# Low-rank feed-forward on one core: ranks of two token tiles turned by one matmul, four result banks, result written over x

## The chip, the core and the metric

The kernel runs on one core of a Trainium2 chip. The metric is the device time of one execution in microseconds (us), lower is better. An execution's time includes what lies around the span of its instructions.

## What is computed

For eight sequences of 256 tokens of width D = 256 the program computes a feed-forward block with low-rank corrections and adds it to x. One correction is common to all sequences, the other belongs to an expert that is chosen per sequence (`expert_ids`, eight experts). F is 1024, each correction has rank 16, ALPHA is 2. Everything is float32.

```python
hidden_i = einsum('bsd,fd->bsf', x, wi)
hidden_i += ALPHA * einsum('bsr,fr->bsf', einsum('bsd,rd->bsr', x, common_wi_a), common_wi_b)
hidden_i += expert_lora(x, expert_ids, experts_wi_a, experts_wi_b)      # 2 * (x A^T) B^T of the sequence's expert
hidden_i = relu(hidden_i)
hidden_o = einsum('bsf,df->bsd', hidden_i, wo)
hidden_o += ALPHA * einsum('bsr,dr->bsd', einsum('bsf,rf->bsr', hidden_i, common_wo_a), common_wo_b)
hidden_o += expert_lora(hidden_i, expert_ids, experts_wo_a, experts_wo_b)
return x + hidden_o
```

## The kernel before

**Steps and stages.** Two sequences (512 tokens, four tiles of 128) make a step; there are four steps, q = 0 to 3. Each step has an up stage (hidden from x) and a down stage (result from hidden). The stages run in the order up 0, up 1, down 0, up 2, down 1, up 3, down 2, down 3. Every engine has its own instruction stream, written out by hand in this order, and the streams meet at counting semaphores only: an engine that waits holds everything behind it in its stream.

**Precision.** Each factor is split into a rounded part (HI) and the remainder (LO) in a type that TensorE multiplies at full rate. A main product is HI x HI + HI x LO + LO x HI, three matmuls; in the low-rank products the parts are stacked along the contraction instead.

**Up stage.** `ranks_in` (L605) multiplies x with the A records of the step's two experts into the bank `bank_low`; it needs `a_stack`, which GpSimd makes from the loaded records in `split_a` (L245). ScalarE and VectorE split the ranks (`ranks_in_hi`, `ranks_in_lo`). For each of eight column tiles m, `up_main` (L569) issues six matmuls of 512 columns and `up_lora` (L595) two of 256. ScalarE takes the relu (`hidden_hi`, L361), VectorE the remainder (`hidden_lo`, L466); after that the PSUM bank is free. From step 2 on, the column tiles go round four banks `bank_h`.

**Down stage.** For each of four token tiles t:
- `down_main` (L637): 24 matmuls of 272 columns into a result bank; 256 columns are the result, 16 the ranks of the expert's correction. The common correction has been folded into wo beforehand (`wo_product`, L623).
- `ranks_hi` (ScalarE, L371) writes the rounded ranks, in four copies; `ranks_lo` (VectorE, L487) the remainders, in two: 96 columns in all.
- `turn` (TensorE, L659): one matmul with the unit matrix transposes these 96 columns of 128 tokens into 96 rows, in a free corner of the same bank.
- `turned_out` (ScalarE, L380) copies them to SBUF (`rank_stack`).
- `fin` (TensorE, L667): one matmul of 256 columns with `bo_stack`, the expert's B of the down stage, adds the correction to the result. B is held as blocks of 32 rows of which 16 are zero.
- `add` (VectorE, L494) adds x (`x_nat`) and writes `o_sb`; `store` (SyncE, L185) sends the tile out.

Three result banks `bank_o` are used in turn (`g % NO`, g the running number of the tile).

**Order on TensorE.** `down` (L716) puts the turn of tile t - 1 in the middle of the main matmuls of tile t and its fin behind them, so each chain from ranks to fin has 12 main matmuls of cover before the turn and 12 after it. The turn and fin of tile 3 come later: in down 0 and 1 the turn stands behind `ranks_in` of step q + 2, and the fin behind the second column tile of that up stage (L712); for step 2 they stand in down 3, and those of step 3 are last of all.

**Order on ScalarE and VectorE in a down stage** (L417, L541). ScalarE: ranks_hi of tile 0, `split_x_hi` of the first half of x for step q + 2, turned_out of tile 0, `split_x_hi` of the second half, then ranks_hi and turned_out of tiles 1 to 3. VectorE: ranks_lo of tile 0, `split_x_lo` of both halves, then add of tile t - 1 and ranks_lo of tile t in turn. Down 2 and 3 have no x to split.

**Order on SyncE** (L221). The queue of transfers for step q: `load_b(q + 3)`, the store of tile 0, `load_x(q + 3)`, from q = 1 on `load_a(q + 2)` and `load_bo(q + 2)`, the stores of tiles 1 to 3, `load_x_nat(q + 2)`. What is for steps 0 to 2 (and x_nat for 0 and 1) is loaded ahead of this loop. So in q = 1 the A records of step 3 are loaded behind the store of tile 0 of step 1:

```python
store(q, 0)
if q + 3 < STEPS:
    load_x(q + 3)
if 1 <= q and q + 2 < STEPS:
    for b in range(PAIR):
        load_a(q + 2, b)
    load_bo(q + 2)
```

**Order on GpSimd** (L290). Before down 0: the splits for steps 0 and 1, `split_bo` for both, `split_a(2)`, `split_b_lo(2, ...)`; then `copy_ao(1, ...)`, which brings the down stage's A of step 1 in as main tiles of down 0 end, `split_bo(2)`, `split_b_lo(3, ...)`, `split_a(3)`, and so on.

## Time and profile before

| | us |
|---|---|
| median of three runs | 123.06 |
| lowest, highest | 122.58, 123.3 |
| the profiled execution | 122.64 |
| its span (first to last instruction) | 120.9 |

TensorE is busy for 113.3 us of the span, VectorE for 53.5, ScalarE for 45.4 and GpSimd for 41.2. In a row of the timeline or of a group, L654 is a line of the kernel; PE is TensorE's matmuls, PEld its weight loads, DVE VectorE, ACT ScalarE, POOL GpSimd, SPq SyncE's queue. `out<-in` are the program's names without buffer numbers, then the shapes, and "x36" counts the instructions merged in the row. A number in square brackets is idle time ahead of the instruction and what ended it. The profile models the ends of matmuls, which overlap: the distance from one row's start to the next one's is what a piece takes in the stream. L654 is `down_main`, L664 `turn`, L673 `fin`, L618 `ranks_in`, L567 `up_main`, L601 `up_lora`, L502 `add`, L377 `ranks_hi`, L385 `turned_out`; L442 is a helper for all remainders with a scale, told apart by the tile.

### The profile page before, as it was taken

The page shows a single profiled execution, that of the slowest core. Times are in us where ns is not written, and L with a number is a line of the kernel's source. Part 1 is how long each engine was busy: PE and PEld are TensorE (multiplying, and loading weights), DVE is VectorE, ACT ScalarE, POOL GpSimd, SP SyncE. Part 2 cuts the span into 40 slices and gives each one's busy share as a digit, 9 for nine tenths or more (in the row PEclk, how much of TensorE's full clock was granted, in tenths as well). Part 3 has the DMA queues.
Part 4 walks back from the last instruction along what each step waited for, and adds up shares of the span by engine and source line. Part 5 has one row for each costly group of instructions (what it writes and reads, how often), then busy time and mean ns, then how long its engine had stood idle before and what let it go on. Part 6 is the DMA issues. An engine that isn't in the chain of part 4 may idle for free.

```text
span 120.9 us, 1964 instructions
## 1 busy us (share of the span) xinstructions
PE 113.3 (94%) x724; PEld 103.4 (86%) x724; DVE 53.5 (44%) x97; ACT 45.4 (38%) x93; POOL 41.2 (34%) x62
## 2 busy tenths in 40 slices
PE   6899949899999999999999999999999999999961
PEld 6688839678889999988889999988889999999950
DVE  4684899799954241134444331234444011111111
ACT  4552929944873411223663511313333111111120
POOL 2037761999999220215573005324000020200000
PEclk9999999999999999999999999999999999999999
DMA  2999899997480017106000025107000011111002
GB/s 85 384 242 350 285 384 346 386 304 249 98 319 0 5 46 217 35 11 217 0 5 0 0 57 163 43 5 216 1 0 0 0 46 46 43 43 42 22 22 87
DMA packets 8635, 14.52 MB, mean 120 GB/s; under 512 B 1026, under 2 KB 5122, under 8 KB 8626
## 3 DMA queue, kind: packets, MB, share of 16 engines
q1 hardware_dynamic: 7906, 13.09, 33.8%
q10 hardware_dynamic: 720, 1.31, 2.9%
q8 instruction: 5, 0.08, 0.3%
q14 instruction: 4, 0.03, 0.1%
HBM read 12.30 MB, written 2.10 MB: 119 GB/s over the span
## 4 chain that ended last, share of the span: by engine, by line
PE 76%; DVE 7%; ACT 6%; DMA 4%; SPq 4%; issue 1%; DVEq 0%
PE bank_o L654 40%; PE bank_h L567 23%; PE bank_h L601 5%; DMA b_raw<-in_rec_b 4%; DVE b_stack L458 3%; ACT hid L365 3%; ACT b_stack L353 2%; PE bank_o L673 2%; PE bank_low L618 2%; PE bank_o L567 1%; DVE low_stack L442 1%; PE bank_low L567 1%; DVE w_raw L480 1%; SPq L199 1%; PE bank_o L664 1%
## 5 line engine op out<-in xcount | busy, mean ns | idle before, releaser
L654 PE MATMUL bank_o<-wcat,hid 128*128 128x272 f32 x384 | 51.4, 290 | 0.0
L654 PEld LDWEIGHTS bank_o<-wcat,hid 128*128 128x128 f32 x384 | 49.7, 189 | 0.0
L567 PE MATMUL bank_h<-xT,wiT 128*128 128x512 f32 x156 | 39.7, 395 | 0.5 <-DVE wiT L512 0.5
L567 PEld LDWEIGHTS bank_h<-xT,wiT 128*128 128x128 f32 x156 | 28.1, 190 | 5.6 <-ACT xT L343 0.7
L442 DVE SCALAR_TENSOR_TENSOR hid<-bank_h,hid 128x512 fp32r<-128x512 f32 x26 | 17.3, 688 | 13.9 <-ACT hid L365 13.9
L502 DVE TENSOR_TENSOR o_sb<-bank_o,x_nat 128x256 f32<-128x256 f32 x16 | 6.8, 425 | 34.2 <-PE bank_o L673 34.2
L365 ACT ACTIVATE hid<-bank_h 128x512 fp32r<-128x512 f32 x26 | 14.8, 598 | 18.5 <-PE bank_h L601 18.2
L260 POOL TENSOR_TENSOR b_stack<-b_raw,b_stack 32x1024 fp32r<-32x1024 f32 x6 | 14.3, 2391 | 7.0 <-ACT b_stack L353 7.0
L278 POOL CAST wcat<-a_raw 128x128 fp32r<-128x128 f32 x8 | 2.3, 289 | 29.2 <-PE bank_o L654 29.1
L377 ACT ACTIVATE rank_sb<-bank_o 128x64 fp32r<-128x64 f32 x16 | 3.6, 225 | 22.3 <-PE bank_o L654 22.3
L601 PEld LDWEIGHTS bank_h<-low_stack,b_stack 128*128 128x128 f32 x52 | 8.7, 189 | 3.9 <-DVE low_stack L442 2.1
L385 ACT CAST rank_stack<-bank_o 96x128 fp32r<-96x128 f32 x16 | 4.2, 262 | 20.4 <-PE bank_o L664 20.4
L601 PE MATMUL bank_h<-low_stack,b_stack 128*128 128x256 f32 x52 | 9.6, 284 | 1.7 <-DVE low_stack L442 1.7
L353 ACT CAST b_stack<-b_raw 128x1024 fp32r<-128x1024 f32 x8 | 8.4, 1053 | 3.8 <-DMA b_raw<-in_rec_b 3.8
L251 POOL CAST a_stack<-a_raw 128x192 fp32r<-128x192 f32 x8 | 2.8, 353 | 16.4 <-DMA a_raw<-in_rec_a 16.2
L447 DVE TENSOR_TENSOR xT<-x_raw,xT 128x512 fp32r<-128x512 f32 x8 | 5.4, 690 | 2.5 <-ACT xT L343 2.5
L271 POOL TENSOR_TENSOR bo_stack<-bo_raw,bo_stack 32x256 fp32r<-32x256 f32 x8 | 6.2, 774 | 0.6
L268 POOL CAST bo_stack<-bo_raw 96x256 fp32r<-96x256 f32 x8 | 3.9, 483 | 7.0 <-issue 6.6
L567 PE MATMUL bank_o<-xT,wiT 128*128 128x512 f32 x24 | 5.8, 391 | 0.0
L343 ACT CAST xT<-x_raw 128x512 fp32r<-128x512 f32 x8 | 4.8, 617 | 0.9 <-DMA x_raw<-in_x_t 0.9
L567 PEld LDWEIGHTS bank_o<-xT,wiT 128*128 128x128 f32 x24 | 4.4, 188 | 0.8
L442 DVE SCALAR_TENSOR_TENSOR rank_sb<-bank_o,rank_sb 128x32 fp32r<-128x32 f32 x16 | 2.9, 183 | 4.8 <-ACT rank_sb L377 4.8
(50 smaller groups left out, 87.3 us busy)
## 6 DMA issues: line engine op xcount, KB each, us to landing
b_raw<-in_rec_b SPq DMA_DIRECT2D x8, 512.0 KB, 5.1
x_nat<-in_x_n SPq DMA_DIRECT2D x4, 512.0 KB, 5.3
out<-o_sb SPq DMA_DIRECT2D x16, 128.0 KB, 1.7
x_raw<-in_x_t SPq DMA_DIRECT2D x6, 256.0 KB, 3.2
w_raw<-in_wo_t SPq DMA_DIRECT2D x4, 256.0 KB, 6.1
w_raw<-in_wi_t ACTq DMA_DIRECT2D x3, 256.0 KB, 4.4
a_raw<-in_rec_a SPq DMA_DIRECT2D x8, 96.0 KB, 3.2
bo_raw<-in_rec_bo SPq DMA_DIRECT2D x8, 96.0 KB, 4.2
```

The lines of the kernel that those rows point to most:

```text
L260: nc.gpsimd.tensor_tensor(rows, b_raw[q % 2][B_LO:B_LO + BLK, b, :], rows.bitcast(F32), ALU.subtract).then_inc(b_lo[q % 2], 1)
L271: nc.gpsimd.tensor_tensor(rows, bo_raw[q % 2][B_LO:B_LO + BLK, b, :], rows.bitcast(F32), ALU.subtract).then_inc(bo_ready, 1)
L343: nc.scalar.copy(xT[q % 2][HI][:, k, :], x_raw[:, k, :]).then_inc(xt_hi, 1)
L353: nc.scalar.copy(b_stack[q % 2][:, b, :], b_raw[q % 2][:, b, :]).then_inc(b_hi, 1)
L365: nc.scalar.activation(hid[q % 2][HI][:, m, :], up_bank(q, m)[:, :], ACT.Relu).then_inc(hid_hi, 1)
L385: nc.scalar.copy(rank_stack[g % 2][:, :], bank_o[g % NO][0:KT, TURN_AT:]).then_inc(turned, 1)
L442: return nc.vector.scalar_tensor_tensor(out=out_, in0=src, scalar=0.0 if scale is None else scale, in1=hi.bitcast(F32), op0=op, op1=ALU.su ...
L447: nc.vector.tensor_tensor(xT[q % 2][LO][:, k, :], x_raw[:, k, :], xT[q % 2][HI][:, k, :].bitcast(F32), ALU.subtract).then_inc(xt_lo, 1)
L502: nc.vector.tensor_tensor(o_sb[:, t, :], bank_o[g % NO][:, at:at + D], x_nat[q % 2][:, t, :], ALU.add).then_inc(added, 1)
L567: nc.tensor.matmul(up_bank(q, m)[:, :], wiT_at(sw, k, m), xT[q % 2][sx][:, k, :], start=start, stop=False)
L601: last = nc.tensor.matmul(up_bank(q, m)[:, cols], b_stack[q % 2][:, b, m * P:(m + 1) * P], low_stack[q % 2][:, cols], start=False, stop=(b ...
L654: last = nc.tensor.matmul(bank_o[g % NO][:, 0:WIN], hid[q % 2][sh][:, m, tok], wcat[sw][:, m, win], start=(m == 0 and i == 0), stop=(m == ...
```

## The change

Two tiles of tokens share one turn. `rank_sb` is laid out as three blocks (rounded, rounded, remainder) of 2 x 16 columns, one half per tile of a pair; ranks_hi and ranks_lo of both tiles fill it, one `turn` of 96 rows transposes both, one `turned_out` copies both. `fin` stays one matmul per tile, with the same `rank_stack` for both: B is held twice, in the first 256 columns with the second tile's rows zero, in the last 256 with the first tile's rows zero, so that each tile's fin picks its own ranks. `bo_raw`, `bo_stack` and their transfers have twice the columns.

In a down stage the turn of tiles 0 and 1 now stands in the middle of tile 2 and their fins behind it; the turn of tiles 2 and 3 stands where that of tile 3 stood, and both their fins where that of tile 3 stood. The orders on ScalarE and VectorE follow. A result bank is now live for longer, so there are four of them, one per tile, and up has three banks of its own; from step 2 on its fourth and fifth column tiles use the first two result banks. The result is written over `x_nat` and stored from there; `o_sb` and VectorE's wait for earlier stores are gone, and instead the load of the next `x_nat` waits for the stores. The streams of GpSimd and the order of SyncE's queue are as before. The diff without unchanged lines:

```diff
-    NO = 3
+    NO = 4
+    NH = 3
...
-bank_h = [ctx.enter_context(nc.psum_tensor(f"bank_h{i}", [P, BANK], F32)) for i in range(4)]
+bank_h = [ctx.enter_context(nc.psum_tensor(f"bank_h{i}", [P, BANK], F32)) for i in range(NH)]
...
 def up_bank(q, m):
...
-        return [bank_h[1], bank_h[2], bank_h[3], bank_o[0], bank_low, bank_h[0], bank_h[1], bank_h[2]][m]
-    return bank_h[m % 4]
+        return [bank_h[1], bank_h[2], bank_o[0], bank_o[1], bank_low, bank_h[0], bank_h[1], bank_h[2]][m]
+    return (bank_h + bank_o[0:2] + bank_h)[m]
...
 def up_bank_free(q, m):
-    if q == 0:
+    if q == 0 or (q > 1 and m in (3, 4)):
...
-    if q == 2 and m < 4:
-        return MF + [6, 7, 8, 3][m]
-    return q * MF + m - 3
+    return (q - 1) * MF + 6 + m if m < NH else q * MF + m - 4
...
-bo_raw = [sb(f"bo_raw{i}", [KT, PAIR, D]) for i in range(2)]
+bo_raw = [sb(f"bo_raw{i}", [KT, PAIR, 2 * D]) for i in range(2)]
...
-bo_stack = [sb(f"bo_stack{i}", [KT, PAIR, D], F32R) for i in range(2)]
+bo_stack = [sb(f"bo_stack{i}", [KT, PAIR, 2 * D], F32R) for i in range(2)]
...
-rank_sb = [sb(f"rank_sb{i}", [P, 6, R], F32R) for i in range(2)]
+rank_sb = [sb(f"rank_sb{i}", [P, 3, 2, R], F32R) for i in range(2)]
...
-o_sb = sb("o_sb", [P, TT, D])
...
     def load_x_nat(q):
...
-            sp.wait_ge(added, (q - 1) * TT)
+            for t in range(TT):
+                sp.wait_ge(stored[t], (q - 1) * 16)
...
     def store(q, t):
...
-        sp.dma_start(ov[q * PAIR + t // SEQ_TILES, t % SEQ_TILES], o_sb[:, t, :]).then_inc(stored[t], 16)
+        sp.dma_start(ov[q * PAIR + t // SEQ_TILES, t % SEQ_TILES], x_nat[q % 2][:, t, :]).then_inc(stored[t], 16)
...
     def ranks_hi(q, t):
...
-        if g >= 2:
-            act.wait_ge(turn_done, g - 1)
+        if g >= 4:
+            act.wait_ge(turn_done, g // 2 - 1)
...
-        nc.scalar.mul(rank_sb[g % 2][:, 0:4, :], bank_o[g % NO][:, at:at + R].unsqueeze(1).broadcast_to([P, 4, R]),
+        nc.scalar.mul(rank_sb[g // 2 % 2][:, 0:2, t % 2, :], bank_o[t][:, at:at + R].unsqueeze(1).broadcast_to([P, 2, R]),
...
     def turned_out(q, t):
-        g = q * TT + t
-        act.wait_ge(turn_done, g + 1)
-        if g >= 2:
-            act.wait_ge(fin_done, g - 1)
-        nc.scalar.copy(rank_stack[g % 2][:, :], bank_o[g % NO][0:KT, TURN_AT:]).then_inc(turned, 1)
+        pair = (q * TT + t) // 2
+        act.wait_ge(turn_done, pair + 1)
+        if pair >= 2:
+            act.wait_ge(fin_done, 2 * (pair - 1))
+        nc.scalar.copy(rank_stack[pair % 2][:, :], bank_o[t][0:KT, TURN_AT:]).then_inc(turned, 1)
...
-        turned_out(q, 0)
+        ranks_hi(q, 1)
...
-        for t in range(1, TT):
-            ranks_hi(q, t)
-            turned_out(q, t)
+        turned_out(q, 1)
+        ranks_hi(q, 2)
+        ranks_hi(q, 3)
+        turned_out(q, 3)
...
     def wo_part_sum(i):
...
-        nc.vector.tensor_tensor(w_raw[:, i, :], bank_o[1 + i % 2][:, :], w_raw[:, i, :], ALU.add).then_inc(wo_sum, 1)
+        nc.vector.tensor_tensor(w_raw[:, i, :], bank_o[2 + i % 2][:, :], w_raw[:, i, :], ALU.add).then_inc(wo_sum, 1)
...
-        lo_part(rank_sb[g % 2][:, 4:6, :], bank_o[g % NO][:, at:at + R].unsqueeze(1).broadcast_to([P, 2, R]),
-                ALPHA, rank_sb[g % 2][:, 0:2, :]).then_inc(rank_lo, 1)
+        lo_part(rank_sb[g // 2 % 2][:, 2, t % 2, :], bank_o[t][:, at:at + R],
+                ALPHA, rank_sb[g // 2 % 2][:, 0, t % 2, :]).then_inc(rank_lo, 1)
...
     def add(q, t):
...
-        if q > 0:
-            dve.wait_ge(stored[t], q * 16)
...
-        nc.vector.tensor_tensor(o_sb[:, t, :], bank_o[g % NO][:, at:at + D], x_nat[q % 2][:, t, :],
+        nc.vector.tensor_tensor(x_nat[q % 2][:, t, :], bank_o[t][:, at:at + D], x_nat[q % 2][:, t, :],
...
-        for t in range(1, TT):
-            add(q, t - 1)
-            ranks_lo(q, t)
+        ranks_lo(q, 1)
+        add(q, 0)
+        add(q, 1)
+        ranks_lo(q, 2)
+        ranks_lo(q, 3)
...
-        add(q, TT - 1)
+        add(q, 2)
+        add(q, 3)
...
     def up_main(q, m):
...
+        elif q > 1:
+            pe.wait_ge(added, (q - 2) * TT + m - NH + 1)
...
-            last = nc.tensor.matmul(bank_o[1 + i % 2][:, jj * D:(jj + 1) * D], common_st[:, m * P:(m + 1) * P],
+            last = nc.tensor.matmul(bank_o[2 + i % 2][:, jj * D:(jj + 1) * D], common_st[:, m * P:(m + 1) * P],
...
-            if g == 0:
-                pe.wait_ge(hid_lo, MF + 4)
-            if g >= NO:
+            if q < STEPS - 1 and t < 2:
+                pe.wait_ge(hid_lo, (q + 1) * MF + [3, 4][t] + (q > 0))
+            elif g >= NO:
...
-                last = nc.tensor.matmul(bank_o[g % NO][:, 0:WIN], hid[q % 2][sh][:, m, tok], wcat[sw][:, m, win],
+                last = nc.tensor.matmul(bank_o[t][:, 0:WIN], hid[q % 2][sh][:, m, tok], wcat[sw][:, m, win],
...
     def turn(q, t):
-        g = q * TT + t
-        if g == 0:
+        pair = (q * TT + t) // 2
+        if pair == 0:
...
-        pe.wait_ge(rank_lo, g + 1)
-        nc.tensor.matmul(bank_o[g % NO][0:KT, TURN_AT:], rank_sb[g % 2][:, :, :].rearrange("p i r -> p (i r)"),
+        pe.wait_ge(rank_lo, 2 * (pair + 1))
+        nc.tensor.matmul(bank_o[t][0:KT, TURN_AT:], rank_sb[pair % 2][:, :, :, :].rearrange("p i s r -> p (i s r)"),
...
     def fin(q, t):
...
-        pe.wait_ge(turned, g + 1)
+        if t % 2 == 0:
+            pe.wait_ge(turned, g // 2 + 1)
...
-        at = OUT_AT[b]
-        nc.tensor.matmul(bank_o[g % NO][:, at:at + D], rank_stack[g % 2][:, :], bo_stack[q % 2][:, b, :],
+        at, of = OUT_AT[b], t % 2 * D
+        nc.tensor.matmul(bank_o[t][:, at:at + D], rank_stack[g // 2 % 2][:, :], bo_stack[q % 2][:, b, of:of + D],
...
+                fin(before, TT - 2)
...
     def down(q, before):
...
-            turn(before, TT - 1)
+            turn(before, 3)
...
-            fin(before, TT - 1)
-        for t in range(1, TT):
-            down_main(q, t, FIRST_HALF)
-            turn(q, t - 1)
-            down_main(q, t, SECOND_HALF)
-            fin(q, t - 1)
+            fin(before, 2)
+            fin(before, 3)
+        down_main(q, 1)
+        down_main(q, 2, FIRST_HALF)
+        turn(q, 1)
+        down_main(q, 2, SECOND_HALF)
+        fin(q, 0)
+        fin(q, 1)
+        down_main(q, 3)
...
-            turn(q, TT - 1)
+            turn(q, 3)
...
-            turn(q, TT - 1)
-            fin(q, TT - 1)
+            turn(q, 3)
+            fin(q, 2)
+            fin(q, 3)
...
-    bo = np.concatenate([np.zeros((E, R, D), np.float32), given["experts_wo_b"].transpose(0, 2, 1)], axis=1)
+    bo = given["experts_wo_b"].transpose(0, 2, 1)
+    bo = np.concatenate([np.concatenate([bo, np.zeros_like(bo)], axis=1), np.concatenate([np.zeros_like(bo), bo], axis=1)], axis=2)
```

## Rows read from the trace of the kernel before

**Rows 1.** The page, part 1: busy us, share of span, instructions.
```profile
PE 113.3 (94%) x724; PEld 103.4 (86%) x724; DVE 53.5 (44%) x97; ACT 45.4 (38%) x93; POOL 41.2 (34%) x62
```

**Rows 2.** Timeline of TensorE, down(1) and the start of up(3): start, length.
```profile
63.69 4.69 PE L654 MATMUL bank_o<-wcat,hid 128*128 128x272 f32 x36
68.22 0.22 PE L664 MATMUL bank_o<-ident,rank_sb 128*96 128x128 f32 x1
...
69.84 0.29 PE L673 MATMUL bank_o<-bo_stack,rank_stack 96*128 96x256 f32 x1
...
71.46 0.22 PE L664 MATMUL bank_o<-ident,rank_sb 128*96 128x128 f32 x1
...
76.45 1.12 PE L618 MATMUL bank_low<-xT,a_stack 128*128 128x256 f32 x8
...
80.28 0.28 PE L673 MATMUL bank_o<-bo_stack,rank_stack 96*128 96x256 f32 x1
```

**Rows 3.** Timeline of all engines, end of the first tile of down(1).
```profile
66.91 0.23 ACT L377 ACTIVATE rank_sb<-bank_o 128x64 fp32r<-128x64 f32 x1 [2.17 <-PE bank_o L654]
67.03 0.61 ACT L343 CAST xT<-x_raw 128x512 fp32r<-128x512 f32 x1
67.17 0.19 DVE L442 SCALAR_TENSOR_TENSOR rank_sb<-bank_o,rank_sb 128x32 fp32r<-128x32 f32 x1 [1.60 <-ACT rank_sb L377]
67.68 0.69 DVE L447 TENSOR_TENSOR xT<-x_raw,xT 128x512 fp32r<-128x512 f32 x1 [0.32 <-ACT xT L343]
...
70.04 0.23 ACT L377 ACTIVATE rank_sb<-bank_o 128x64 fp32r<-128x64 f32 x1 [0.77 <-PE bank_o L654]
```

**Rows 4.** Timeline of all engines, down(1), from the first add to ranks_in.
```profile
70.16 0.42 DVE L502 TENSOR_TENSOR o_sb<-bank_o,x_nat 128x256 f32<-128x256 f32 x1 [0.17 <-PE bank_o L673]
...
70.62 0.33 SPq L187 DMA_DIRECT2D out<-o_sb  x1
71.20 0.89 SPq L168 DMA_DIRECT2D a_raw<-in_rec_a  x2
...
73.39 0.34 POOL L251 CAST a_stack<-a_raw 128x192 fp32r<-128x192 f32 x1 [8.97 <-DMA a_raw<-in_rec_a]
...
74.66 0.32 POOL L254 TENSOR_TENSOR a_stack<-a_raw,a_stack 128x64 fp32r<-128x64 f32 x1
...
76.33 1.03 PEld L618 LDWEIGHTS bank_low<-xT,a_stack 128*128 128x128 f32 x8
```

**Rows 5.** Timeline of all engines, the end of the kernel.
```profile
116.25 0.28 PE L673 MATMUL bank_o<-bo_stack,rank_stack 96*128 96x256 f32 x1
116.45 0.22 ACT L377 ACTIVATE rank_sb<-bank_o 128x64 fp32r<-128x64 f32 x1 [1.29 <-PE bank_o L654]
116.57 0.42 DVE L502 TENSOR_TENSOR o_sb<-bank_o,x_nat 128x256 f32<-128x256 f32 x1 [2.73 <-PE bank_o L673]
116.91 0.18 DVE L442 SCALAR_TENSOR_TENSOR rank_sb<-bank_o,rank_sb 128x32 fp32r<-128x32 f32 x1
...
117.14 0.30 PE L664 MATMUL bank_o<-ident,rank_sb 128*96 128x128 f32 x1 [0.61 <-DVE rank_sb L442]
...
117.80 0.38 PE L673 MATMUL bank_o<-bo_stack,rank_stack 96*128 96x256 f32 x1 [0.35 <-ACT rank_stack L385]
118.22 0.42 DVE L502 TENSOR_TENSOR o_sb<-bank_o,x_nat 128x256 f32<-128x256 f32 x1 [1.13 <-PE bank_o L673]
```

**Rows 6.** Busy time by window: length, PE, PEld, DVE, ACT, POOL, PEclk, DMA.
```profile
16.00:17.00 1.00, 0.00 (x0) 0.00 (x0) 0.97 (x2) 0.00 (x0) 0.92 (x3) 1.00 1.00 387
```

**Rows 7.** Timeline of TensorE, first up stage.
```profile
17.12 1.22 PE L601 MATMUL bank_h<-low_stack,b_stack 128*128 128x256 f32 x8 [1.71 <-DVE low_stack L442]
```

**Rows 8.** The page, parts 5 and 6: a group's busy us, mean ns; a DMA's landing.
```profile
L271 POOL TENSOR_TENSOR bo_stack<-bo_raw,bo_stack 32x256 fp32r<-32x256 f32 x8 | 6.2, 774 | 0.6
...
a_raw<-in_rec_a SPq DMA_DIRECT2D x8, 96.0 KB, 3.2
```

**Rows 9.** Timeline of GpSimd, down(0).
```profile
43.23 0.29 POOL L278 CAST wcat<-a_raw 128x128 fp32r<-128x128 f32 x1 [3.25 <-PE bank_o L654]
```

## The prediction

> **What bounds the kernel now.** I read the page's first part first: TensorE is busy 94% of the span, no other engine comes near that [rows 1]. An average over stages says little, so next came TensorE's own timeline, where the thing to look for is a gap. From about 27 us up to the last main matmul there is none: each piece starts in the slot in which the piece before it ends, as the stage down(1) shows [rows 2]. So whatever is taken out of TensorE's stream there is won at full price, and whatever it has to wait for is lost at full price, unless a later wait swallows it. That makes two questions: how much stream goes, and which of the waits that are now met in time come late after the reordering. For these I read the timeline of all engines, once around the end of the first tile of down(1) [rows 3], once along the chain that brings in the A records of up(3) [rows 4]; and the end of the kernel, where the engines work one after another [rows 5].
>
> The profiled execution took 122.64 us, 0.42 less than the median of the runs shown (123.06). The sum is made against 122.64. About 0.6 us (0.5%) is what a measurement of this kernel can tell from no change.
>
> **Part 1: eight turns fewer.** The 36 main matmuls from 63.69 to 68.22 take 4.53 us, so twelve take 1.51. From the turn at 68.22 to the fin at 69.84 is 1.62, from that fin to the turn at 71.46 again 1.62: a turn takes 0.11 us of the stream, a fin 0.11 [rows 2]. Sixteen turns become eight of the same shape (96 stationary columns, 128 moving), and the sixteen fins stay; one turn stands behind the last main matmul in both kernels. **-0.88 us** ahead of that point. ScalarE's eight missing copies and the smaller rank operations are work of engines that wait for TensorE anyway: nothing, except where they stand in a chain below.
>
> **Part 2: the turn of the first pair waits.** The turn of tiles 0 and 1 stands twelve matmuls behind tile 1, and needs ranks_lo of tile 1. In down(0) and down(1) that is queued on VectorE behind split_x_lo of half 1 of x, which needs split_x_hi of half 1, and ScalarE now does that behind ranks_hi of tile 1. Before, it stood one tile earlier, which is why the first pair of chains met their turns. Let N be the slot of the first matmul behind tile 1. ranks_hi starts 0.20 behind the slot (69.84 to 70.04), split_x_hi 0.12 behind it (66.91 to 67.03), split_x_lo 0.65 later (67.03 to 67.68) [rows 2, 3]. The next VectorE instruction starts 0.08 before the one ahead has run its length (0.42 long, next at 0.34), so ranks_lo starts 0.61 behind the 0.69 long split_x_lo, and the turn's weight load 0.23 behind ranks_lo [rows 3, 5]. That is N + 1.81. On plan the turn's matmul would come twelve main matmuls behind N, at N + 1.51, its weight load 0.12 ahead of it as at 76.33 and 76.45, so at N + 1.39 [rows 2, 4]. TensorE stalls 0.42 us, in two stages: **+0.84 us**. Bounds: nothing, if VectorE and ScalarE overlap more than in these rows, and 0.50 per stage if a turn that starts from a standstill takes 0.30 in place of 0.22, as the last one does [rows 2, 5]. I keep 0.42, since every step of it has a row of the same shape. Down(2) and down(3) have no x to split: ranks_lo is there 0.46 behind the slot, no stall.
>
> **Part 3: the records of up(3) come late.** The fin of tile 0 moves from the middle of the tile stream to behind tile 2. It releases add, add releases the store of tile 0, and on SyncE's queue the loads of the A records for step 3 (and of bo) stand behind that store. The chain of down(1): fin starts 69.84, add 70.16, store issued 70.62, A load issued 71.20, GpSimd's a_stack begins 73.39, its last part ends at 74.66 + 0.32 = 74.98 [rows 2, 4]. From fin to records: 5.14 us; with the 0.05 that a waiting weight load takes after its releaser (116.91 + 0.18 to 117.14 [rows 5]) 5.19. Now it has slack: ranks_in of up(3) loads weights at 76.33, 1.35 behind 74.98 [rows 4]. After the change, between the start of that fin and the weight load of ranks_in stand only two fins (0.22) and the 24 matmuls of tile 3 (3.02), less the 0.12 by which a weight load leads: 3.12 us. The stall is 5.19 - 3.12 = **+2.07 us**, all of it on TensorE's stream, once: step 2 is loaded before the loop, and later steps don't exist. Behind ranks_in wait ranks_in_hi, the turn of tile 3 and up_main of the next step, all shifted alike. Bounds: the record needed 2.19 from issue to GpSimd's start here; the median of the eight A loads is 3.2 [rows 8], which gives +1.0; downward there is little, as the load was alone behind one store. I take 2.19, the same load at the same place. The bo transfers issued behind it double in size, but stand behind it in the queue.
>
> **Part 4: the end.** Before, from the slot behind the last main matmul (116.25): add of tile 3 starts at +1.97. After: ranks_hi +0.20, ranks_lo 0.26 behind it with no add in its way (66.91 to 67.17), turn 0.23, fin of tile 2 0.66 behind the turn (the copy between them included), its add 0.42, add of tile 3 0.34: +2.11. The store is issued 0.46 behind an add, but the store of tile 2 now goes at +2.23 and holds SyncE for 0.33, or 0.58 if it goes as long as between the issues at 70.62 and 71.20. So the last store goes at +2.57 to +2.81 in place of +2.43 [rows 3 to 5]: **+0.25 us**, and two stores that land together may take a little more.
>
> **Part 5: what costs nothing, and what covers it.** Twice the columns of bo, the down stage's B: eight GpSimd operations for steps 0 and 1, four casts and four subtractions, of which the slower kind takes 0.77 in the mean. Were each to take that much more, 6.2 us, copy_ao at 43.23, which has 3.25 idle ahead of it, would come 3.0 later, at about 46; TensorE needs it at 63.69 [rows 2, 8, 9]. The larger bo transfers stand on the queue behind everything that the first two up stages wait for. Result over x: VectorE loses waits that never held it, but the load of x_nat now waits on SyncE for four stores to land; behind it stands only the next stage's first store, some ten microseconds later, and x_nat itself is needed two stages on. Three banks for up: the fourth and fifth column tile go to result banks whose adds were done a whole stage earlier. If one of these covers were missing, its price would be a stall of TensorE's stream of that length.
>
> **Sum:** -0.88 + 0.84 + 2.07 + 0.25 = +2.28 us. On the profiled 122.64 that is 124.92, on the median 125.34. I forecast **125.2**, between the two.
>
> **Clock.** The new gap of 2.07 us would be the longest without a matmul in the kernel. The longest now is the 1.71 us ahead of 17.12, and from 16 to 17 us, with TensorE wholly idle, the granted clock reads 1.00 [rows 6, 7]: 2.4 GHz, the higher of its two levels. The Trainium skill, "TensorE: Matmul & The Clock Gate", part 1 (The HAM clock gate), says that the clock goes to half when TensorE has been idle, and that work has to earn it back; by that rule the gap is paid a second time, and the time would be that of the last rival. No row here shows the lower level, and the gap that comes nearest speaks for the higher one.
>
> **Rivals.**
> - *No slower (0.09).* The A records are not the last to come. This decides at 3.12 us from fin to records: below that, part 3 is nothing, and the sum is -0.88 + 0.84 + 0.25 = +0.21 (123.1 on the middle of 122.64 and 123.06); with part 2 at nothing too, -0.63, or 122.2. For it: GpSimd's times are rough, and the stall would be the first in this stretch. Against it: store, load, landing and two splits are in program order and took 5.14, and even without the landing's 2.19 they would fill 2.95 of the 3.12. Faster by over 0.5% needs both parts to fall: 0.03.
> - *The turn does not wait (0.08).* Only part 2 falls: +1.44, or 124.3. For it: steps overlap at 0.08 to 0.1 us each. Against: five steps, each with its row, exceed the cover of 1.39 by 0.42.
> - *The load lands later (0.07).* At the median 3.2: +3.3, or 126.2.
> - *The turns were free (0.03).* If weight loads and not slots set the pace, nothing is won: +3.2, or 126.0.
> - *The clock falls in the gap (0.04).* Then the eight matmuls of ranks_in, the turn and twelve of up behind it, from 76.45 on, run at half clock: these 3.8 us take twice as long, 129. I worked the length out from the start of ranks_in at 76.45 and the fin that stands 12 up matmuls on, at 80.28 [rows 2].
>
> **How the numbers follow.** The forecast has 0.69. The range 124.2 to 126.5 holds it with its bounds, the case without part 2 and the two cases near 126; it leaves out the no-slower rival and the clock, with some of the edges. Slower by over 0.5%: all but the first rival, 0.91; within 0.5%: 0.06; faster: 0.03.
>
> **What would show it.** In the profile after: eight turns in place of sixteen; in down(1) a gap of about 2.1 us on TensorE ahead of ranks_in, released by GpSimd's a_stack, which itself starts late behind the A record; gaps of about 0.4 us ahead of the first turn in down(0) and down(1), released by VectorE's rank_sb, none in down(2) and down(3); the last add some 2.1 us behind the last main matmul's slot. In down(0) ranks_in has no gap. The prediction is wrong if TensorE's stream stays whole in down(1), if the a_stack no longer waits for a store that waits for a fin, or if the granted clock leaves 1.00 after the gap.

## The result, and the profile after

| | before | after |
|---|---|---|
| median of four runs, us | 123.18 | 124.53 |
| lowest, highest | 122.58, 123.31 | 124.3, 125.05 |
| the profiled execution | 122.64 | 125.05 |
| its span | 120.9 | 123.3 |

The ratio is 1.0137, with a 95% interval of 1.0086 to 1.0189: the change makes the kernel slower by 1.1 to 2.3 us. A second timing of both kernels (e5) gave 1.0143 (1.0075 to 1.0212); a ratio leaves out runs that are more than 1.5% above the fastest of their kernel, here two of six and in e2 three of thirteen, all five at a lower mean TensorE clock, while a median counts them.

The two profiled executions are 2.40 us apart in span, more than the medians, since that of before is a short one and that of after the longest of its four. They are good to compare all the same: down(0) starts at 36.78 in both, so what makes the difference in span lies behind it.

TensorE's timeline of the kernel after, down(0) to the start of up(3), which answers to [rows 2] (L658 is `down_main`, L669 `turn`, L679 `fin`, L622 `ranks_in`, L569 `up_main`):

```profile
36.78 7.71 PE L658 MATMUL bank_o<-wcat,hid 128*128 128x272 f32 x60
44.81 0.27 PE L669 MATMUL bank_o<-ident,rank_sb 128*96 128x128 f32 x1 [0.32 <-DVE rank_sb L443]
44.92 1.71 PE L658 MATMUL bank_o<-wcat,hid 128*128 128x272 f32 x12
...
63.97 7.71 PE L658 MATMUL bank_o<-wcat,hid 128*128 128x272 f32 x60
...
71.92 1.72 PE L658 MATMUL bank_o<-wcat,hid 128*128 128x272 f32 x12
73.48 0.41 PE L679 MATMUL bank_o<-bo_stack,rank_stack 96*128 96x256 f32 x2
73.73 3.17 PE L658 MATMUL bank_o<-wcat,hid 128*128 128x272 f32 x24
78.88 1.19 PE L622 MATMUL bank_low<-xT,a_stack 128*128 128x256 f32 x8 [1.99 <-issue]
79.90 0.23 PE L669 MATMUL bank_o<-ident,rank_sb 128*96 128x128 f32 x1
...
82.77 0.40 PE L679 MATMUL bank_o<-bo_stack,rank_stack 96*128 96x256 f32 x2
```

From 36.78 the turn of the first pair was due 60 main matmuls later, 7.55 us, at 44.33; it came late and the next piece starts at 44.92, 0.53 behind plan (a turn on time takes a slot of 0.06). In down(1) the piece behind the turn starts at 71.92 in place of 71.58: 0.34. And ranks_in, due at 73.73 + 3.02 = 76.75, starts at 78.88 behind an idle 1.99 that the profile puts down to nobody ("issue"); from there to the next turn it takes 1.02, where before it was 0.96 (from the 76.45 of [rows 2] to the turn at 77.41): 2.13 + 0.06 = 2.19 lost. That turn in the kernel before:

```profile
77.41 0.23 PE L664 MATMUL bank_o<-ident,rank_sb 128*96 128x128 f32 x1
```

The same stretch of the kernel after on the other engines, which answers to [rows 4]:

```profile
73.80 0.76 DVE L501 TENSOR_TENSOR x_nat<-bank_o,x_nat 128x256 f32<-128x256 f32 x2 [2.07 <-PE bank_o L679]
74.25 0.33 SPq L187 DMA_DIRECT2D out<-x_nat  x1
...
74.83 0.89 SPq L168 DMA_DIRECT2D a_raw<-in_rec_a  x2
...
76.94 0.34 POOL L251 CAST a_stack<-a_raw 128x192 fp32r<-128x192 f32 x1 [12.24 <-DMA a_raw<-in_rec_a]
...
78.04 0.34 POOL L251 CAST a_stack<-a_raw 128x192 fp32r<-128x192 f32 x1 [0.36 <-DMA a_raw<-in_rec_a]
78.46 0.32 POOL L254 TENSOR_TENSOR a_stack<-a_raw,a_stack 128x64 fp32r<-128x64 f32 x1
```

The add of tile 0 starts at 73.80 where it started at 70.16 in [rows 4], and store, A load and a_stack follow as before. The second record came later than the first split's end, 0.36 us of idle, and the last split ends at 78.78, right ahead of ranks_in's weight load. The end of the kernel, which answers to [rows 5]:

```profile
118.60 0.20 ACT L377 ACTIVATE rank_sb<-bank_o 128x32 fp32r<-128x32 f32 x1 [3.05 <-PE bank_o L658]
...
119.06 0.30 PE L669 MATMUL bank_o<-ident,rank_sb 128*96 128x128 f32 x1 [0.50 <-DVE rank_sb L443]
...
120.13 0.76 DVE L501 TENSOR_TENSOR x_nat<-bank_o,x_nat 128x256 f32<-128x256 f32 x2 [1.13 <-PE bank_o L679]
120.58 0.81 SPq L187 DMA_DIRECT2D out<-x_nat  x2
```

From the last ranks_hi to the end of the span it is 123.3 - 118.60 = 4.70 us, before 120.9 - 116.45 = 4.45.

### The profile page after: what moved, and what is told of

Read it like the earlier page. It is cut to its first block, busy times and chain, and to the rows that moved or that the text cites. A ratio compares the mean times of both kernels' runs of the same rounds, so it can differ in the third digit from the quotient of the medians.

```text
span 123.3 us, 1933 instructions
## 1 busy us (share of the span) xinstructions
PE 113.9 (92%) x716; PEld 103.1 (84%) x716; DVE 53.1 (43%) x97; ACT 42.8 (35%) x85; POOL 48.2 (39%) x62
## 3 DMA queue, kind: packets, MB, share of 16 engines
q1 hardware_dynamic: 7906, 13.88, 36.2%
## 4 chain that ended last, share of the span: by engine, by line
PE 71%; DVE 7%; ACT 7%; DMA 5%; issue 4%; SPq 3%; DVEq 0%; ACTq 0%
PE bank_o L658 37%; PE bank_h L569 17%; PE bank_o L569 7%; DMA b_raw<-in_rec_b 4%; PE bank_h L605 3%; DVE b_stack L459 3%; ACT hid L365 3%; ACT b_stack L353 2%; PE bank_low L622 2%; PE bank_o L679 2%; DMA idt<-in_ids 1%; PE bank_o L605 1%; DVE low_stack L443 1%; PE bank_low L569 1%; DVE w_raw L481 1%
## 5 line engine op out<-in xcount | busy, mean ns | idle before, releaser
L658 PE MATMUL bank_o<-wcat,hid 128*128 128x272 f32 x384 | 50.3, 289 | 0.0
L658 PEld LDWEIGHTS bank_o<-wcat,hid 128*128 128x128 f32 x384 | 48.9, 188 | 0.0
L569 PE MATMUL bank_h<-xT,wiT 128*128 128x512 f32 x120 | 31.5, 404 | 0.5 <-DVE wiT L511 0.5
L569 PEld LDWEIGHTS bank_h<-xT,wiT 128*128 128x128 f32 x120 | 22.2, 195 | 4.8 <-ACT xT L343 0.7
L443 DVE SCALAR_TENSOR_TENSOR hid<-bank_h,hid 128x512 fp32r<-128x512 f32 x20 | 13.3, 687 | 9.8 <-ACT hid L365 9.8
L569 PE MATMUL bank_o<-xT,wiT 128*128 128x512 f32 x60 | 15.1, 392 | 0.0
L501 DVE TENSOR_TENSOR x_nat<-bank_o,x_nat 128x256 f32<-128x256 f32 x16 | 6.0, 419 | 16.7 <-PE bank_o L679 16.7
L569 PEld LDWEIGHTS bank_o<-xT,wiT 128*128 128x128 f32 x60 | 10.8, 188 | 1.9
L271 POOL TENSOR_TENSOR bo_stack<-bo_raw,bo_stack 32x512 fp32r<-32x512 f32 x8 | 10.6, 1326 | 0.6
L443 DVE SCALAR_TENSOR_TENSOR hid<-bank_o,hid 128x512 fp32r<-128x512 f32 x10 | 6.7, 685 | 4.6 <-ACT hid L365 4.6
L268 POOL CAST bo_stack<-bo_raw 96x512 fp32r<-96x512 f32 x8 | 5.8, 720 | 6.6 <-issue 6.2
L365 ACT ACTIVATE hid<-bank_o 128x512 fp32r<-128x512 f32 x10 | 6.0, 612 | 3.5 <-PE bank_o L605 3.4
```

What stands on the lines that cost most here:

```text
L268: nc.gpsimd.tensor_copy(bo_stack[q % 2][:, b, :], bo_raw[q % 2][:, b, :]).then_inc(bo_hi, 1)
L271: nc.gpsimd.tensor_tensor(rows, bo_raw[q % 2][B_LO:B_LO + BLK, b, :], rows.bitcast(F32), ALU.subtract).then_inc(bo_ready, 1)
L365: nc.scalar.activation(hid[q % 2][HI][:, m, :], up_bank(q, m)[:, :], ACT.Relu).then_inc(hid_hi, 1)
L443: return nc.vector.scalar_tensor_tensor(out=out_, in0=src, scalar=0.0 if scale is None else scale, in1=hi.bitcast(F32), op0=op, op1=ALU.su ...
L501: nc.vector.tensor_tensor(x_nat[q % 2][:, t, :], bank_o[t][:, at:at + D], x_nat[q % 2][:, t, :], ALU.add).then_inc(added, 1)
L569: nc.tensor.matmul(up_bank(q, m)[:, :], wiT_at(sw, k, m), xT[q % 2][sx][:, k, :], start=start, stop=False)
```

## The experiments

Eleven runs follow, of nine kernels (e5 is the changed kernel again, e6 the kernel of e3, e9 that of e7). A ratio is against the kernel before, in runs on the same chip. A timed median also has the first 36 us in it, where down(0) starts anywhere between 36.2 and 37.8 us in the profiles; so for the small effects I also give the **stretch**, from the first main matmul of down(0) to the last ranks_hi of a kernel's profile: 79.67 before (36.78 to 116.45), 81.82 after (36.78 to 118.60).

**e1: the records early.** SyncE issues the loads of step 3's records ahead of the store of tile 0:

```diff
+ if 1 <= q and q + 2 < STEPS:
+     for b in range(PAIR):
+         load_a(q + 2, b)
+     load_bo(q + 2)
  store(q, 0)
  if q + 3 < STEPS:
      load_x(q + 3)
- if 1 <= q and q + 2 < STEPS:
-     ...
```

> The changed kernel with the A and bo records of step 3 loaded ahead of the store of tile 0 in place of behind it. Theory (the records come late because their load stands behind a store that now waits for a later fin): the gap of 2.0 us on TensorE ahead of ranks_in of up(3) goes, nothing else moves, 124.5 becomes about 122.4. Rival 1 (ranks_in waits for something else there, x or the bank of ranks; the profile names no releaser): the gap stays and the time stays at 124.5. Rival 2 (GpSimd, which works longer on the doubled bo, would be late with a_stack even with an early load): the gap shrinks to the part that GpSimd needs, with the time between 122.5 and 124.

122.77 us (before 122.72; ratio 1.001, 0.9975 to 1.0046). Its TensorE timeline in down(1):

```profile
73.29 3.17 PE L658 MATMUL bank_o<-wcat,hid 128*128 128x272 f32 x24
76.30 1.13 PE L622 MATMUL bank_low<-xT,a_stack 128*128 128x256 f32 x8
```

Its queue on SyncE has the load far ahead:

```profile
56.74 0.88 SPq L168 DMA_DIRECT2D a_raw<-in_rec_a  x2
```

24 main matmuls behind 73.29 ranks_in starts, with no gap. The gap was the records', and nothing else: the stretch is 79.51. Both rivals fall. The median stands 0.4 over the forecast, within what the first 36 us vary.

**e2: the split early.** ScalarE does `split_x_hi` of the second half ahead of the ranks of tile 1:

```diff
- ranks_hi(q, 1)
  if q + 2 < STEPS:
      split_x_hi(q + 2, 1)
+ ranks_hi(q, 1)
  turned_out(q, 1)
```

> The changed kernel with ScalarE's split of the second half of x ahead of the ranks of tile 1 in place of behind them. Theory (the first turn of down(0) and down(1) waits for ranks_lo of tile 1, which stands on VectorE behind the remainder of that half of x): both gaps go, and as the record chain of down(1) starts at a fin behind that turn, it shifts too and the gap of 2.0 us stays: 0.8 to 0.9 us less, about 123.7. Rival (the gap ahead of ranks_in takes up what is won ahead of it): only down(0) counts, 0.5 less, about 124.0. Second rival (the turn waits for ScalarE's or VectorE's own length, whatever the order): 124.5.

124.56 us, ratio 1.0117 (1.0077 to 1.0156): by time alone it can't be told from the changed kernel. The trace tells it. The first turn of down(1) is on plan (64.67 to 72.22, 7.55 us), that of down(0) 0.13 late, and the gap ahead of ranks_in is there as before, 2.06 us. But in the profiled execution the clock fell behind that gap. TensorE's timeline of this kernel, and then its busy time by window (columns as in [rows 6], the granted clock behind POOL's):

```profile
79.31 1.84 PE L622 MATMUL bank_low<-xT,a_stack 128*128 128x256 f32 x8 [2.06 <-issue]
...
84.76 0.40 PE L679 MATMUL bank_o<-bo_stack,rank_stack 96*128 96x256 f32 x2
```

```profile
79.00:80.00 1.00, 0.69 (x4) 0.73 (x5) 0.00 (x0) 0.00 (x0) 0.92 (x4) 0.77 0.25 76
...
81.00:82.00 1.00, 1.00 (x4) 0.82 (x4) 0.00 (x0) 0.71 (x2) 0.00 (x0) 0.50 0.00 0
...
83.00:84.00 1.00, 1.00 (x6) 0.82 (x5) 0.00 (x0) 0.00 (x0) 0.00 (x0) 1.00 0.00 0
```

The granted clock is 0.50 from about 79.5 to 83: 1.2 GHz, the lower level. From the start of ranks_in to the fin behind twelve up matmuls it takes 84.76 - 79.31 = 5.45 us, in the changed kernel's profile, where the clock stays at 1.00, 82.77 - 78.88 = 3.89: **1.56 us** for the lower clock. So ahead of the gap the edit wins all of down(1)'s 0.34 and 0.35 of down(0)'s 0.53, and in this execution the clock takes it back; what the edit is worth in the mean is not settled by e2, but by e3.

**e3: both edits together.**

> Both edits together. Theory: what is left against the kernel before is eight turns less (-0.88) and the longer end (+0.25): 0.6 us less than before, about 122.6; by the sum of the two gaps taken off the changed kernel's median, 121.6. Rival (the doubled bo or the bank order costs something that the two gaps now hide): 123.2 or more. Rival (turns were free on TensorE): 123.4.

122.13 us, ratio 0.9955 (0.992 to 0.9991). The same kernel once more, **e6**:

> The kernel with the early records and the early split once more, as the measure for the two below. Theory: 0.3 to 0.7% under the kernel before, 122.1 where before is 122.7, and no run with a mean clock under 0.985 and a longer time, since there is no gap. Rival: the earlier 0.45% was chance, and the ratio is 1.00.

0.9979 (0.9941 to 1.0018), and no profile of either shows the clock below 1.00 ahead of the last matmuls. The stretch is 78.93 and 78.97, against 79.67 before: 0.70 to 0.74 less, where eight turns should give 0.88. The missing 0.14 to 0.18 is in down(0), where the first turn is still 0.14 to 0.17 late. VectorE and GpSimd there, in e3:

```profile
38.52 5.18 POOL L260 TENSOR_TENSOR b_stack<-b_raw,b_stack 32x1024 fp32r<-32x1024 f32 x2
...
40.75 3.50 DVE L448 TENSOR_TENSOR xT<-x_raw,xT 128x512 fp32r<-128x512 f32 x2 [0.34 <-ACT xT L343]
...
44.18 0.16 DVE L443 SCALAR_TENSOR_TENSOR rank_sb<-bank_o,rank_sb 128x16 fp32r<-128x16 f32 x1
...
44.48 0.27 PE L669 MATMUL bank_o<-ident,rank_sb 128*96 128x128 f32 x1
```

The two split_x_lo take 3.50 us in place of 2 x 0.69; the second alone 2.87. They end at 44.25, 0.55 behind the end of GpSimd's subtraction on b_stack at 43.70.

**e4: the kernel before with the records late.** Their loads stand behind the store of tile 1 and not of tile 0:

```diff
- if 1 <= q and q + 2 < STEPS:
-     ...
  for t in range(1, TT):
      store(q, t)
+     if t == 1 and 1 <= q and q + 2 < STEPS:
+         for b in range(PAIR):
+             load_a(q + 2, b)
+         load_bo(q + 2)
```

> The kernel before with one edit: the A and bo records of step 3 are loaded behind the store of tile 1 in place of tile 0, which is one tile (3.24 us) later. Theory: the 1.35 us of slack are used up and TensorE stalls 1.9 us ahead of ranks_in of up(3): 123.2 becomes about 125.1. Rival (the chain from fin to records is shorter than the trace has it, or a late record is hidden by other work): under 0.5 us more, 123.7 at most.

124.47 us, ratio 1.014 (1.0084 to 1.0197): 1.75 us more, and its stretch is 81.42, 1.75 more too. One edit in SyncE's queue makes the kernel before as slow as the changed one, with ranks_in again behind a gap that the profile gives no releaser:

```profile
77.85 1.19 PE L618 MATMUL bank_low<-xT,a_stack 128*128 128x256 f32 x8 [1.51 <-issue]
```

**e5: the changed kernel again**, for the clock.

> The changed kernel as it is, beside the others on one chip. Theory: 1.2 to 1.5% over the kernel before, about 124.4. The gap ahead of ranks_in is near the length at which the clock fell in the profiled execution of the kernel with the early split (2.06 us there, 1.99 here, where it did not). Theory of a brink: one to four runs in ten show a mean clock of 0.985 or less and are 1 to 2 us longer than the rest. Rival (the clock had nothing to do with the gap): no run of this kernel shows it.

124.65 us, ratio 1.0143. Two of six runs have a mean clock of 0.983 and 0.986 and take 126.86 and 125.89; the others 123.88 to 124.95 at 0.991 to 0.993. The mean clock is weak evidence alone, since it also falls after the last matmul, and runs without this gap reach as low (0.980 in one of the kernel before, 0.982 in one of e7). With e2's profile and e11 it fits the brink; that the clock fell behind the gap in these two runs is not shown. The profile is of another of the six:

```profile
73.13 3.17 PE L658 MATMUL bank_o<-wcat,hid 128*128 128x272 f32 x24
77.90 1.19 PE L622 MATMUL bank_low<-xT,a_stack 128*128 128x256 f32 x8 [1.60 <-issue]
```

The second record was there in time: the gap is 1.60, the clock stays at 1.00 behind it, the stretch is 81.36, and the loss at ranks_in, worked out as above, 1.82 (due at 73.13 + 3.02, started at 77.90, 0.07 more to the turn).

**e11: the gap made longer.** In the changed kernel `load_bo(q + 2)` goes ahead of the two `load_a`:

> The changed kernel with the two bo records of step 3 loaded ahead of the two A records in place of behind them. The A records come at least 1.0 us later (two issues of 0.45 and their bytes ahead in the queue), so the gap on TensorE ahead of ranks_in grows from 2.0 to 3.0 or more. Theory of the clock (such a gap can drop the clock to its lower level, as in the profiled execution with the early split): most runs show it, and the time is the gap's 1.0 to 1.5 plus about 1.5 for the lower clock over the changed kernel: 127. Rival (the clock stays at 1.00 after the gap): 125.6 to 126.

128.51 us, ratio 1.046 (1.0399 to 1.052), over both forecasts; all six runs have a mean clock of 0.972 to 0.985.

The rows that answer to e2's, of this kernel:

```profile
79.81 1.63 PE L622 MATMUL bank_low<-xT,a_stack 128*128 128x256 f32 x8 [3.35 <-issue]
...
85.28 0.40 PE L679 MATMUL bank_o<-bo_stack,rank_stack 96*128 96x256 f32 x2
```

```profile
79.00:80.00 1.00, 0.19 (x1) 0.23 (x2) 0.00 (x0) 0.00 (x0) 0.86 (x4) 1.00 0.03 8
...
81.00:82.00 1.00, 1.00 (x6) 0.90 (x5) 0.00 (x0) 0.42 (x2) 0.25 (x1) 0.50 0.00 0
...
84.00:85.00 1.00, 1.00 (x6) 0.83 (x5) 0.00 (x0) 0.00 (x0) 0.00 (x0) 1.00 0.06 16
```

The gap is 3.35 us, the clock drops to 0.50 behind it, and ranks_in to fin takes 85.28 - 79.81 = 5.47 us, 1.58 more than at the higher level, as in e2. The stretch is 84.76, 2.94 more than in the first profile of the changed kernel: the longer gap (1.36) and the clock (1.58). That execution took 127.55 us and is the shortest of the six; what makes the others up to 1.7 longer is open. So a late record is paid twice where the clock falls behind its gap. The gaps read are 1.60 and 1.99 (not fallen), 2.06 and 3.35 (fallen); there may be other conditions than length, which I have not tried.

**e8: each turn twice**, on the kernel with both edits; the first of the two writes to the free corner of the partner tile's bank.

> The kernel with both edits, each of its eight turns issued twice, the first time into the free corner of the partner tile's bank, which nothing reads: the same result with 16 turns. Theory (a turn takes 0.11 us of TensorE's stream): 0.8 to 0.9 us over the kernel with both edits, about 123.0, which is what the change saves. Rival (turns are nearly free, the kernel with both edits gains by something else): within 0.3 of the kernel with both edits.

0.9991 (0.995 to 1.0031), 122.72 us: 0.1 to 0.4% over the two timings of that kernel (by the ratios), less than forecast. By time the rival is not excluded: beside e6, on the same chip, the median is 0.18 us more, within its 0.3. The traces decide. In them two tiles with a doubled turn take 6.46 to 6.48 us in place of 6.39 (down(2), turn to turn): 0.08 for a second turn right behind the first. Seven of them lie in the stretch, 0.56; the stretch is 0.82 longer than e6's. Of the rest 0.21 is in down(0): GpSimd's second subtraction on b_stack ends 7.15 us behind the start of the stage (43.57 - 36.42) in place of 6.94 (44.35 - 37.41), and with it split_x_lo and the first turn come that much later. Turns apart are dearer, and that is what the change removes: two tiles with two turns take 6.50 in the kernel before (71.46 - 68.22 = 3.24, and 3.26 for the next, in down(1)), with one turn 6.39 in the one after, so 0.11 each. By the traces they are not free; the 0.11 stands.

**e7: the end split.** On the kernel with both edits, tiles 2 and 3 of the last step are turned by one matmul each (`turn_last`, `fin_last` and ScalarE's `turned_last` are turn, fin and turned_out with counts of their own). VectorE's order is untouched: ranks_lo of tile 3 stays ahead of the add of tile 2, where the kernel before has it behind. TensorE's stream in `down`:

```diff
+ if q == STEPS - 1:
+     down_main(q, 3, FIRST_HALF)
+     turn_last(2)
+     down_main(q, 3, SECOND_HALF)
+     fin_last(2)
+     turn_last(3)
+     fin_last(3)
+     return
  down_main(q, 3)
  ...
- elif q == STEPS - 1:
-     turn(q, 3)
-     fin(q, 2)
-     fin(q, 3)
```

> The kernel with both edits, and in the last step the tiles 2 and 3 turned by one matmul each, as in the kernel before, with ranks_lo of tile 3 ahead of the add of tile 2. One turn more (+0.11) lies ahead of the end, but only one fin, one add and one store are left behind the last rank: add of tile 3 at +1.77 in place of +2.11, and the last store does not wait on SyncE for the one before it (0.13). Theory: 0.3 to 0.4 us under the kernel with both edits, about 121.8. Rival (the landing of the last store sets the end, and it lands no sooner alone): no change.

122.38 us, ratio 0.9953 (0.9906 to 1.0001), beside 122.54 for the kernel with both edits. From last ranks_hi to the end of the span it is 119.4 - 115.26 = 4.14 us in place of 4.62, for one turn more (stretch 79.03 in place of 78.97). Timed again as **e9**:

> The kernel with both edits and the split end once more, as the measure for the next one. Theory: 0.4 to 0.8% under the kernel before. Rival (the 0.47% of its first timing was chance): 0.2% or less.

121.55 us, ratio 0.9888 (0.9842 to 0.9935), more than forecast. The two timings of this kernel lie 0.8 us apart; the sign is the same.

**e10: bo's second split later.** On e9's kernel, GpSimd splits step 1's bo behind B of step 2:

```diff
  split_bo(0)
- split_bo(1)
  split_a(2)
  ...
  split_b_lo(2, 1)
  pool.wait_ge(b_lo[0], 2 * PAIR)
+ split_bo(1)
```

> As the one ahead, with GpSimd's split of bo for step 1 moved behind its split of the up stage's B for step 2. In the kernel with both edits the second split_x_lo of down(0) took 2.87 us in place of 0.69 and ended 0.6 behind GpSimd's long subtraction, which the doubled bo had pushed back by 3.2 us; the first turn of down(0) came 0.14 to 0.19 late. Theory (the two engines' operations of that kind do not run side by side): the split_x_lo is back to 0.69, or held by at most one shorter bo subtraction of 1.3, the turn of down(0) comes on time, and 0.1 to 0.2 us go. Rival (split_x_lo was long for another reason, the data of x): 2.87 stays.

121.39 us, ratio 0.988 (0.9824 to 0.9936), the lowest median of all, though not told apart from e9 (121.55) by time. Its trace in down(0):

```profile
40.63 1.28 POOL L271 TENSOR_TENSOR bo_stack<-bo_raw,bo_stack 32x512 fp32r<-32x512 f32 x1
40.92 2.56 DVE L458 TENSOR_TENSOR xT<-x_raw,xT 128x512 fp32r<-128x512 f32 x2 [0.34 <-ACT xT L343]
41.98 0.96 POOL L268 CAST bo_stack<-bo_raw 96x512 fp32r<-96x512 f32 x1
...
44.51 0.22 PE L679 MATMUL bank_o<-ident,rank_sb 128*96 128x128 f32 x1
```

The turn comes at 44.51, exactly 7.55 us behind the 36.96 at which down(0) starts. The longer split_x_lo takes 1.55 us (2.87 before), and both now end at 43.48, 0.54 behind GpSimd's cast (41.98 + 0.96). The stretch is 78.86, 0.17 less than e9's 79.03.

## Why the prediction was right, and where its sizes were off

The forecast was slower with 0.91, by 2.28 us, 125.2 in a range of 124.2 to 126.5; measured were 124.53 and 124.65, +1.4%, at the low end. Term by term, two profiled executions of the changed kernel against that of the kernel before:

| term | forecast | profile after | profile of e5 |
|---|---|---|---|
| eight turns fewer (0.11 each, by pairs of tiles) | -0.88 | -0.88 | -0.88 |
| first turn of down(0), down(1) waits | +0.42, +0.42 | +0.53, +0.34 | +0.41, +0.35 |
| records of step 3 late | +2.07 | +2.19 | +1.82 |
| the end | +0.25 | +0.25 | +0.22 |
| sum | +2.28 | +2.43 | +1.92 |
| difference from the start of down(0) to the end of the span | | 2.40 | 1.91 |

So the mechanism held in every term. That the sum came so near in the first profile is partly luck: one wait was larger and the other smaller than forecast, and another execution of the same kernel gives half a microsecond less.

- **Part 1** held as worked out; e8's traces, not its time, speak against the rival of free turns.
- **Part 2** held as a mechanism: e2 and e3 bring down(1)'s turn to plan by order alone. The rival that it does not wait falls. What I mis-sized is down(0): the step "every step of it has a row of the same shape" took split_x_lo at 0.69 from a stage in which GpSimd was idle. In the first profile of the kernel after it takes 0.81 there, as the timeline of all engines in down(0) shows:

```profile
43.75 0.29 POOL L278 CAST wcat<-a_raw 128x128 fp32r<-128x128 f32 x1
43.77 0.81 DVE L448 TENSOR_TENSOR xT<-x_raw,xT 128x512 fp32r<-128x512 f32 x1 [2.33 <-ACT xT L343]
44.12 0.78 POOL L280 TENSOR_TENSOR wcat<-a_raw,wcat 128x128 fp32r<-128x128 f32 x1
```

In e5's profile, of the same kernel, VectorE starts 0.02 ahead of GpSimd and not behind it, keeps its 0.69, and the turn waits 0.41, as forecast:

```profile
43.26 0.69 DVE L448 TENSOR_TENSOR xT<-x_raw,xT 128x512 fp32r<-128x512 f32 x1 [2.29 <-ACT xT L343]
43.28 0.81 POOL L278 CAST wcat<-a_raw 128x128 fp32r<-128x128 f32 x1
...
44.18 0.27 PE L669 MATMUL bank_o<-ident,rank_sb 128*96 128x128 f32 x1 [0.20 <-DVE rank_sb L443]
```

- **Part 5** said that the doubled bo is covered, and looked only at who waits for GpSimd. It also moves GpSimd's work in time: the subtractions on b_stack now end at 43.69 in place of 39.98, beside VectorE's splits of x. Before, then after:

```profile
35.24 4.74 POOL L260 TENSOR_TENSOR b_stack<-b_raw,b_stack 32x1024 fp32r<-32x1024 f32 x2
```

```profile
38.48 5.21 POOL L260 TENSOR_TENSOR b_stack<-b_raw,b_stack 32x1024 fp32r<-32x1024 f32 x2
```

That has a price: 0.12 us in the first profile of the changed kernel, nothing in e5's, 0.14 to 0.18 in e3 and e6; e10, which moves only one split of bo, takes it away. The cover named there was right for copy_ao, which came at 43.75, and not the whole account.
- **Part 3** is shown by e1, which removes the whole gap, and by e4, which makes it in the kernel before. Its size depends on when the second record lands: 2.19 of stall where GpSimd had to wait for it, 1.82 where not. I took the landing of one execution as fixed. That the timed difference is 1.35 to 1.7 us, where the two profiles have 1.91 and 2.40, is not fully accounted for: some of it is that the execution profiled before is 0.54 below the median of its runs, and the first 36 us vary by more than what is left.
- **Part 4** held to the digit in the first profile. In e7 one fin, one add and one store fewer behind the last rank bring the end from 4.62 to 4.14, under the 4.45 of the kernel before; what each of the three costs is not shown.
- **The clock.** I gave its fall 0.04 and 3.8 us. It is seen to fall behind this gap in the profiles of e2 and e11, and not in the two of the changed kernel itself; time and mean clock suggest it for all runs of e11, and perhaps for two of e5. The price is 1.56 to 1.58 us, since the clock is back at 1.00 by 83 to 84, in the middle of the stretch that I had at half clock throughout. The argument that "the gap that comes nearest speaks for the higher one" was too strong: 1.71 without a fall says little about 2.06. The prediction cites the Trainium skill, "TensorE: Matmul & The Clock Gate", part 1 (The HAM clock gate), for a clock that goes to half when TensorE has been idle. The profiles of e2 and e11 agree with it (0.50 behind 2.06 and 3.35 us); behind the 1.99 and 1.60 us of the changed kernel's own profiles the clock stayed at 1.00.
- **No slower** falls: from the fins at 73.48 to the end of the records' split at 78.78 it is 5.30 us in the profile after, more than 3.12, and e1 shows that the gap hangs on it.

What was won is there: freed of both waits, the same idea is 0.2 to 0.45% faster than the kernel before (e6, whose interval reaches no difference, and e3), with the end split 0.5 to 1.1% (e7, e9), and with bo's split moved as well 1.2% in one timing (e10: 121.39 where before has 123.16).

## What to carry to other kernels

When work is gathered into pairs, the first of the pair gets later: follow what its completion releases, through every queue, and above all loads that stand in program order behind a store. A transfer queue in which a load waits behind a store that it has nothing to do with is a debt that any reordering can call in; moving the load ahead cost nothing here and was worth 1.3%. A wait in the trace without a releaser ("issue") can still be a wait for a semaphore: an experiment that removes the candidate settles it.

## What the runs showed of the hardware that was not expected

VectorE's split_x_lo, a subtraction that reads two SBUF tiles, takes 0.69 us alone. In three profiles in which GpSimd had an operation under way as it started, it ended 0.54 to 0.55 us behind the end of that operation: 44.25 behind 43.70 in e3, 43.48 behind 42.94 in e10, 44.58 behind 44.04 in the changed kernel (rows above). GpSimd is held in its turn: its subtraction on wcat behind that split takes 0.78 in the changed kernel at 44.12, 0.46 at 45.06 in e10, and in e5 its cast, started 0.02 behind the split, takes 0.81 in place of 0.29. A start some hundredths of a microsecond earlier decides which of the two waits. The Trainium skill, "SBUF — State Buffer", section "SBUF: two separate sides", says that VectorE and GpSimd share a pair of ports which one operation holds to its end, among others VectorE's with two SBUF inputs; these rows agree with it. The other finding is the clock: a gap of 2.06 us on TensorE, itself caused by two records of 96 KB each that were loaded late, was followed in e2's profile by a fall that cost another 1.56 us.
